# The selection of a tile's rows leads its attention by two tiles instead of three

**Profiler page.** How to read it: one execution, slowest core, us unless ns; L and a number is a source line. 1 busy time by engine, 2 the same in 40 slices (tenths; PEclk the granted TensorE clock), 3 DMA queues, 4 the chain that set the end, 5 groups by cost and what they waited for, 6 DMA issues and landing times. The chain is left out here.

```text
span 5584.4 us, 117033 instructions
## 1 busy us (share of the span) xinstructions
PE 4553.9 (82%) x38688; PEld 3932.1 (70%) x38688; DVE 3301.0 (59%) x13079; ACT 2434.6 (44%) x6089; POOL 2410.9 (43%) x2326
## 2 busy tenths in 40 slices
PE   3458788888888788888888878888888878888996
PEld 2457677777777677777778767777777767777874
DVE  3666566665656566666555656666566656666321
ACT  1234444544444344445444444454444444554531
POOL 1443545444444344536443354544443544554400
PEclk9678788997998888889799878899789878998985
DMA  1223333333333333323333333333322333333410
GB/s 26 77 78 97 88 88 87 89 88 72 86 86 91 85 91 91 93 81 97 77 79 99 88 88 90 90 88 90 74 82 82 96 88 93 99 97 88 99 52 1
DMA packets 285121, 465.03 MB, mean 83 GB/s; under 512 B 99296, under 2 KB 99872, under 8 KB 284512
## 3 DMA queue, kind: packets, MB, share of 16 engines
q1 hardware_dynamic: 205472, 304.93, 19.3%
q0 software_dynamic: 73856, 151.27, 11.1%
q10 hardware_dynamic: 5184, 1.18, 0.1%
HBM read 455.98 MB, written 1.18 MB: 82 GB/s over the span
## 5 line engine op out<-in xcount | busy, mean ns | idle before, releaser
L622 POOL DMA_INDIRECT rows<-kv_table,row_i x2304 | 2391.7, 1038 | 2901.3 <-POOLq L620 2179.0
L1034 ACT ACTIVATE weight<-lifted_ps 128x512 f32<-128x512 f32 x1152 | 686.1, 596 | 1713.7 <-ACTq L1033 1704.5
L783 PE MATMUL lifted_ps<-part,spread 128*128 128x128 bf16 x13824 | 1272.3, 231 | 164.9 <-PEq L773 97.5
L760 PE MATMUL found_ps<-table,weight 128*128 128x128 f32 x9216 | 1365.5, 294 | 8.5 <-PEq L755 7.6
L783 PEld LDWEIGHTS lifted_ps<-part,spread 128*128 128x128 bf16 x13824 | 1073.7, 105 | 230.6 <-issue 197.2
L760 PEld LDWEIGHTS found_ps<-table,weight 128*128 128x128 f32 x9216 | 1206.6, 204 | 29.6 <-issue 17.7
L785 PE MATMUL lifted_ps<-barred,closed 128*128 128x128 bf16 x4608 | 1064.1, 231 | 0.0
L1013 ACT ACTIVATE rows<-rows,row_w 128x128 f32<-128x128 f32 x2304 | 700.5, 390 | 238.1 <-ACTq L1010 238.0
L1366 DVE TENSOR_TENSOR rows<-rows 128x1024 f32<-128x1024 f32 (+2 forms) x432 | 337.1, 780 | 262.4 <-DVEq L1363 218.9
L785 PEld LDWEIGHTS lifted_ps<-barred,closed 128*128 128x128 bf16 x4608 | 481.6, 105 | 0.9 <-issue 0.8
L650 PE MATMUL heads_ps<-kT,qmT 64*128 64x512 f32 (+3 forms) x960 | 456.8, 588 | 31.1 <-PEq L823 16.2
(11 more groups left out here) (207 smaller groups left out, 5415.3 us busy)
## 6 DMA issues: line engine op xcount, KB each, us to landing
table<-slots SPq DMA_DIRECT2D x1152, 256.0 KB
rows<-kv_table,row_i POOLq DMA_INDIRECT x2304
out<-outt ACTq DMA_DIRECT2D x36, 32.0 KB
patch<-x_in SPq DMA_DIRECT2D x64, 16.0 KB, 2.3
w_s<-w SPq DMA_DIRECT2D x2, 256.0 KB, 4.3
posb<-pos SPq DMA_DIRECT2D x1, 256.0 KB, 2.9
b_s<-b SPq DMA_DIRECT2D x1, 256.0 KB, 7.1
keys_bd<-keysT SPq DMA_DIRECT2D x16, 8.0 KB, 1.6
```

What stands on the lines that cost most here:

```text
L622: pool.indirect_dma_start(out=rows[:, g % RING, r, :], out_offset=None, in_=kv_table, in_offset=bass.IndirectOffsetOnAxis(ap=row_i[:, i % ...
L760: last = mm(found[:, g * P:(g + 1) * P], weight[:, n % 2, m * P:(m + 1) * P], table[:, n % STREAM, m * P:(m + 1) * P], start=(c + m == 0), ...
L783: mm(o, s, part[:, w, g * P:(g + 1) * P], start=(w == 0), stop=False)
L1034: nc.scalar.activation(weight[:, n % 2, :], lifted[:], ACT.Exp).then_inc(weight_ready, 1)
```

**Timings so far.**

- median of three runs: 5592.7 us (5592.59 to 5594.13)
- profiled execution, its own time: 5586.47 us
- span of the profile: 5584.4 us
- TensorE matmul, busy: 4553.9 us (82%)
- TensorE weight load, busy: 3932.1 us (70%)
- VectorE, busy: 3301.0 us (59%)
- ScalarE, busy: 2434.6 us (44%)
- GpSimd, busy: 2410.9 us (43%)
- mean granted clock: 0.847

**Task.**

```python
h = h + _L0_attn_ref(_layernorm(h), Wq, Wk, Wv)          # not causal: all tokens of an image
# product-key memory, 8 heads, on x = layernorm(h)
q = (x @ Wq).reshape(b, n, HEADS, DIM) * DIM ** (-0.5)
kv_scores, indices = _pk(x, Wq_pk, pk_keys)               # two top-16 of 64 keys, top-16 of their 256 sums
ind = indices + arange(HEADS) * NUM_KV
k = einsum('bnhk,bnhkd->bnhd', kv_scores, keys_table[ind])
v = einsum('bnhk,bnhkd->bnhd', kv_scores, values_table[ind])
attn = softmax(where(causal, einsum('bihd,bjhd->bhij', q, k), neg))
out = einsum('bhij,bjhd->bhid', attn, v) @ Wo
```

**Change tried.** LEAD goes from 3 to 2, and the second stretch ahead of the loop selects one tile instead of two. By the formulas that use LEAD, the loop's step s selects tile s+2, and the next image's `front` is spread over six steps instead of five.

```diff
-LEAD = 3
+LEAD = 2
...
     run(name, (select(0, 0), {}, select_stages(0)))
     run(name, (gather(0, 0), {}, GATHER), (lookup(0, 0), {}, LOOKUP),
-        (chain_of(select(0, 1), select(0, 2)), {}, SELECT + SELECT))
+        (select(0, 1), {}, SELECT))
     run(name, (heads(0, 0), {}, heads_stages(1)), (gather(0, 1), {2: (0, 0)}, GATHER),
         (lookup(0, 1), {len(LOOKUP) - 1: (0, 0)}, LOOKUP), (select(0, LEAD), {}, SELECT))
     with engine.Fori(0, BATCH - 1) as b:
         for s in range(1, NT + 1):
             step(b, s)
```

**Forecast.** TensorE was taken to bound the step (busy 126.36 of 143.50 us). From 5593 us, a net lead-in gain of 16 and a loop loss of 65 gave 5642; predicted were 5637 us, range 5575 to 5695.

**After the run.** Slower: a run takes 0.99% more time than it did.

The changed kernel takes 5651.2 us (median of five runs, 5626.58 to 5658.74) against 5592.7 us: a ratio of 1.0099, 95% interval 1.0074 to 1.0124, so 1% slower. The profiled execution took 5657.47 us, its span is 5655.4 us, 71.0 us more than before.

What follows compares the result with a forecast made beforehand.

Steps and rivals of the forecast that it cites:

- the forecast one: Loop step start: row_i is written late, gathered rows land late, and in-order ScalarE stands before copies heads and lookup need.
- about 9 us: Start of a tight loop step: ScalarE stands this long, as rows need 22.5 us and only 13.4 us are there.
- 28 us of stall per image: Loop: ScalarE's stall at tight step starts, about 110 us for the four images.
- some three steps of nine: Loop: this many steps have the tight 13.4 us gap; others have more than 22 us.
- 65 of 110 us of stand: Loop: TensorE's 17 us of idle time per step absorbs some stall, so 65 us of about 110 reach the end.
- a gain of 34: Lead-in: the stretch beside the first lookup falls from 152.07 to about 118 us with one selection instead of two.
- about 18 us go back: Last image: the deferred selection lengthens one step; without a selection it lasts 124.41 us, its like with one 146.00.
- The other side: Loop: row_i comes earlier or TensorE absorbs the stalls; only the lead-in counts, about 5577 us; faster by over 0.2%: 0.23.

**Why the prediction was right.**

Forecast were 5637 us, slower, by a net of three terms: the lead-in gives 34 us, the last image takes back 18, and late row lists cost 65 in the loop. Measured were 5651.2 us. The cause was named rightly; all three sizes were too small, a gain in the loop was not seen, and the errors partly cancelled. That the total came within 14 us is in part luck.

**The main cause is the late row list.** With a lead of two, the list that a tile's gather reads is written at the end of the step just before its rows are scaled. In the changed kernel, with each gather given the list of the tile before and the order of work untouched, the time fell from 5651.2 to 5508.3 us, by 143. In the kernel of before, with each gather given the list of the tile after, the part behind the first step rose from 5114.1 to 5258.6 us. So removing the lateness removes the loss, and the lateness alone makes it.

**The sum as measured.** With the kernel with the early list as the middle term, the 71.0 us between the profiled spans come apart as follows (one profiled execution each): the lead-in and the first step give 76.1 us, the later steps up to the last image's start give 34.7, the last image takes back 34.0, and the late list costs 147.8.

**The chain was the forecast one.** It runs from the list over 16 DMA issues, their landing and ScalarE's scaling to TensorE, which waits behind ScalarE. At one boundary ScalarE reached the scaling at 2205.33 us and stood 17.02 us, with work in its list behind it that needed none of those rows, and TensorE ran dry for 14.26 us. The Trainium skill, page "PSUM — Partial Sum Buffer", section "Engine vs sequencer instructions", says that ScalarE's queue is strictly first in, first out; the 17.02 us with runnable work behind agree. Over the loop behind the first step, TensorE's waits for the probabilities and copies that ScalarE makes at the start of a step grew by 113.5 us, of 120.6 us lost there. Moving the scaling of each group 10 us later in the plan did not help: that kernel took 5767.9 us and ScalarE stood 506.3 us for rows instead of 448.9. TensorE hardly waited for the heads' copies any more (3.2 us in all), but in one step it waited 22.0 us for a copy that the experts need, behind a stand of 20.6 us. So the copies for the heads are not a special victim; other work that follows a scaling waits as well.

**The step that was mis-sized: "about 9 us" of stand at a tight boundary, "28 us of stall per image".** ScalarE's waits for rows rose by 211 us over four images, 53 per image. The 9 us were right for one kind of boundary: where the list came 13.9 us ahead of the heads (2340.85 to 2354.77), ScalarE stood 9.5 us. Two things were missed.

- ScalarE can reach the scaling well ahead of the heads' first matmul. At the boundary above it was 6.8 us ahead (2205.33 against 2212.09), as its own work of the old step was done by then. The way from list to scaled rows took 24.9 us there (2197.47 to 2222.35), against 22.5 in the run's first gather. So 14.6 us from the list to the heads' start cost 17 us, not 9.
- More steps are affected than "some three steps of nine". In the second image ScalarE stood 10.3, 9.1, 17.0, 9.5 and 7.9 us at the starts of five steps, where it had stood 2.9, 3.6, 5.3, 0.6 and 0 us before the change. Their lists came 23.2, 21.5, 14.6, 13.9 and 17.6 us ahead of the heads.

**The share that reaches the end was about right.** Forecast were 65 of 110 us of stand, 0.59. Against the kernel with the early list, ScalarE's waits are 221 us longer (448.9 - 227.5) and the time is 143 us longer, 0.65.

**The lead-in gave more: "a gain of 34".** Up to the first heads it gave 28.8 us (its second stretch fell from 152.07 to 123.30, where 118 had been estimated). But the second selection had not ended there before: its list is written at 355.44 us, 43 us into the first step. Without it that step fell from 157.8 to 136.9 us although it now has a late list, and to 115.3 with the early list. The gain is 49.6 us with the late list, 76 with the early one; 4.9 of the 76 lie ahead of the first heads, where that kernel's first gather need not wait for its own selection.

**The last image took more: "about 18 us go back".** The two steps that the forecast compared, 124.41 and 146.00 us, already differ by 21.6. With the early list, the last image lasts 1302.8 us against 1268.8 before, 34 us for the selection that it took over; 24 of them are in the step where it runs (124.4 to 148.5 us).

**The other side was real and far off.** It was forecast as 5577 us if the lists came early enough or TensorE absorbed the stalls; with the lists early the kernel took 5508.3 us. Beside the lead-in, the loop from the first image's second step to the last image's start gave 35 us there (3810.7 us against 3845.3 before), which the forecast did not have. It stays when the front is put back to five steps as well (3803.8 us), so of the change only the new order of work in the steps is left for it. In the kernel with the early list the three loop steps with eight-tile heads are 50 us shorter together than before, while other steps are longer; why was not separated. The front's new spread over six steps was no cause of the loss: put back to five steps alone, the changed kernel took 5664.3 us, not measurably different.

**What to carry to other kernels.**

How far ahead a producer must run is set by the latest place where its result is written in a step, plus the way from there to the first use, against the moment when the consuming engine reaches that use in its own list. When that moment comes before the data, the engine's whole list stands, and the loss lands on work that has nothing to do with the data. Before shortening a lead, find for every product of the stage its last write and its first reader in the trace: here the changed kernel's loop left 14 to 46 us from `row_i` to the next heads, where some 32 were needed at the worst boundary (24.9 from list to scaled rows, and ScalarE 7 us ahead of the heads).

**What the runs showed of the hardware that was not expected.**

One group of 16 indirect DMAs takes GpSimd 19.7 to 24.3 us to issue in the changed kernel: an instruction is mostly recorded with 0.94 us, and the next starts 1.25 us after its start. At the boundary told above the group took 21.9 us (2198.59 to 2220.49). The rows were scaled 1.9 us after the record of the last issue ended (2220.49 to 2222.35), so 21.9 of the 24.9 us from list to rows are issuing, not transfer. The Trainium skill, page "Perfetto Trace Analysis", section "DMA Instruction — SWDGE (GPSIMD)", says that the recorded end of such an instruction is the end of descriptor generation and not of the data movement; the 1.9 us agree.

The changed kernel's runs spread over 0.57% (5626.58 to 5658.74 us), more than those of before (5589.77 to 5598.88). The quickest had a mean granted clock of 0.859 and the others 0.842 to 0.850, but the slowest had 0.850, so the clock alone does not order them.
